# Context projections of a cross-attention moved into a scan of eight steps, and two layers' convolution taps loaded by broadcast DMA

### What is the reference?

```
p = silu(ctx @ pre_w1) @ pre_w2;  h = concat([p, x])          # 64 + 256 positions, width 128
for l in range(4):                                            # Mamba layers
    xi, z = split(rmsnorm(h, norm_w[l]) @ in_proj_w[l].T)     # 256 channels each
    xi = silu(causal_conv4(xi, conv_w[l]) + conv_b[l])
    dt, Bm, Cm = split(xi @ x_proj_w[l].T);  dt = softplus(dt @ dt_proj_w.T + dt_proj_b)
    hs[t] = exp(dt*A) * hs[t-1] + dt * Bm * xi                # 16 states per channel
    h = h + ((sum_s hs*Cm + xi*D) * silu(z)) @ out_proj_w[l].T
x = rmsnorm(h)[:, 64:]
x = attn(ln1(x), ln1(x), Wq1, Wk1, Wv1, Wo1) + x              # 16 heads of 64
x = attn(ln2(x), ctx,    Wq2, Wk2, Wv2, Wo2) + x              # ctx: 64 positions of width 96
x = geglu_ff(ln3(x)) + x
```

### What was edited?

The context's work leaves the attention phase and goes into the first six steps of the scan, as one product (`context(c)`) and one evacuation on ScalarE (`context_out(c)`) a step: two for the keys, two for the values, two for G. G goes to HBM in step 6 and comes back in the second phase. The weights of the self-attention, loaded in step 3 before, come in step 6, as their buffers hold the context's weights until then. The taps of layers 2 and 3 come by a broadcast DMA into the place of the folded weights, so that their fold reads SBUF and TensorE spreads only those of layers 0 and 1. On VectorE `drive(U, 3)` now stands ahead of `gate(U - 1, 1)`.

```diff
@@ sync, first phase
-            sp.dma_start(rows[0:L, :], dram["cw"]).then_inc(taps_in, 16)
+            sp.dma_start(rows[0:2, :], dram["cw"][0:2]).then_inc(taps_in, 16)
...
                 sp.dma_start(ip[:, l, 0:DI], dram["ip"][l][:, 0:DI]).then_inc(front_in[l], 16)
+                if l >= 2:
+                    sp.dma_start(cw[:, l], dram["taps"](l)).then_inc(front_in[l], 16)
...
-                elif f + 1 == L:
+                if f == 0:
+                    sp.dma_start(wq[0:CD, :], dram["wk2"]).then_inc(wk2_in, 16)
+                if f == 1:
+                    sp.dma_start(wk[0:CD, :], dram["wv2"]).then_inc(wv2_in, 16)
+                if f == 2:
+                    sp.dma_start(wv[:], dram["wq2"]).then_inc(wq2_in, 16)
+                if f == STEPS - 2:
+                    for part in range(2):
+                        sp.wait_ge(ctx_out, ctx_outs(5 + part))
+                        sp.dma_start(dram["g"][part], gT[part][:]).then_inc(g_stored, 16)
+                    sp.wait_ge(g_stored, 16 * 2)
                     for dst, src in dram["later"]:
                         sp.dma_start(dst, src).then_inc(later_in, 16)
@@ scalar, first phase
+            def context_out(c):
+                act.wait_ge(ctx_done, c + 1)
+                if c < 2:
+                    nc.scalar.activation(kT[c], psP[0][:], ACT.Copy, scale=QSCALE).then_inc(ctx_out, 1)
+                elif c < 4:
+                    nc.scalar.activation(vT[:, (c - 2) * CTXW:(c - 1) * CTXW], psP[0][:], ACT.Copy).then_inc(ctx_out, 1)
+                else:
+                    dst = gT[c - 4][:].rearrange("p (b a e s) -> p a b e s", b=B, a=HALF, e=2)
+                    for e in range(2):
+                        nc.scalar.activation(dst[:, :, :, e, :], psP[e][:].rearrange("p (a b s) -> p a b s", b=B, s=SC),
+                                             ACT.Copy).then_inc(ctx_out, 1)
...
-                for i in (3, 5, 6, 2, 7, 8):
+                for i in (3, 5, 6):
+                    decay(U, i)
+                if 1 <= U <= NCTX:
+                    context_out(U - 1)
+                for i in (2, 7, 8):
                     decay(U, i)
                 square(f)
@@ vector, first phase
             def fold(l):
-                dve.wait_ge(taps_spread, l + 1)
-                dve.wait_ge(front_in[l], 16)
...
+                if l < 2:
+                    dve.wait_ge(taps_spread, l + 1)
+                    dve.wait_ge(front_in[l], 16)
+                    taps = psB[l][:].rearrange("p (k e) -> p k e", e=DI)
+                else:
+                    dve.wait_ge(front_in[l], 16 * 2)
+                    taps = cw[:, l]
...
                 if U > 0:
+                    drive(U, 3)
                     gate(U - 1, 1)
-                if U > 0:
-                    drive(U, 3)
                 scan(U, 2)
@@ tensor, first phase
+            def context(c):
+                pe.wait_ge(proj_evac, (c + 2) * NU)
+                pe.wait_ge((wk2_in, wv2_in, wq2_in)[c // 2], 16)
+                if c >= 4:
+                    pe.wait_ge(ctx_out, ctx_outs(2))
+                for i in range(HALF):
+                    cols = slice((c % 2 * HALF + i) * P, (c % 2 * HALF + i + 1) * P)
+                    out = slice(i * B * SC, (i + 1) * B * SC)
+                    if c < 4:
+                        last = nc.tensor.matmul(psP[0][:, out], (wq, wk)[c // 2][0:CD, cols], ctxT[:], start=True, stop=True)
+                    else:
+                        for e in range(2):
+                            half = slice(e * DH, (e + 1) * DH)
+                            last = nc.tensor.matmul(psP[e][:, out], wv[half, cols], kT[c - 4][half, out],
+                                                    start=True, stop=True)
+                last.then_inc(ctx_done, 1)
...
             in_x(0, 1)
-            spread_taps(2)
             x_proj(0)
             in_z(0, 0)
             in_z(0, 1)
-            spread_taps(3)
             dt_proj(0, 0)
             dt_proj(0, 1)
 
-            pe.wait_ge(folded, L)
+            pe.wait_ge(folded, 2)
             for g in SELECTED:
                 spread(g)
...
                     for i in range(3, NP - 2):
+                        if i == NG + 2 and U < NCTX:
+                            context(U)
                         reduce(U, i)
@@ attention phase, tensor (keys_out, g_out on ScalarE and values_out on VectorE go with them)
-                    context_kv(wk2, 0, bR)
-                    context_kv(wk2, 1, bW)
-                if h == HEADS + 2:
-                    pe.wait_ge(ctx_act, 1)
-                    context_kv(wv2, 0, bR)
-                    pe.wait_ge(ctx_act, 2)
-                    context_kv(wv2, 1, bW)
-                if h == HEADS + 5:
-                    pe.wait_ge(ctx_dve, 2)
-                    context_g(0)
-                if h == HEADS + 7:
-                    pe.wait_ge(ctx_act, 4)
-                    context_g(1)
@@ build
+        def taps(l):
+            s = ins["cw"][l:l + 1].rearrange("a k e -> a (k e)").broadcast_to([P, DC * DI])
+            return s.rearrange("p (k e) -> p k e", e=DI)
```

More of the change, by code:

```diff
@@ L85, in heads_of_first, with mamba_phase @@
             big[:, 2 * n:3 * n].rearrange("p (t e) -> p t e", e=INNER))
-def mamba_phase(nc, H, X, XN, vec, eye, ones, ctxT, wq, wk, big, dram):
+NCTX = 6
+CTXW = HALF * B * SC
+def mamba_phase(nc, H, X, XN, vec, eye, ones, ctxT, wq, wk, wv, vT, big, dram):
     ctx = ExitStack()
@@ L156, in mamba_phase @@
         heads_done, heads_evac = sem("heads_done"), sem("heads_evac")
+        wk2_in, wv2_in, wq2_in = sem("wk2_in"), sem("wv2_in"), sem("wq2_in")
+        ctx_done, ctx_out, g_stored = sem("ctx_done"), sem("ctx_out"), sem("g_stored")
         block = ctx.enter_context(nc.Block())
@@ L164, in seq, with ctx_outs @@
             return H[:, U % B, :]
+        kT = [t[:].rearrange("p b s -> p (b s)") for t in (X, XN)]
+        gT = (wq, wk)
+        def ctx_outs(c):
+            return min(c, 4) + 2 * max(c - 4, 0)
         def drives(U, i):
@@ L519, in fold @@
             def fold(l):
-                dve.wait_ge(taps_spread, l + 1)
-                dve.wait_ge(front_in[l], 16)
-                nc.vector.tensor_tensor(cw[:, l], ip[:, l, 0:DI].unsqueeze(1).broadcast_to([P, DC, DI]),
-                                        psB[l % 2][:].rearrange("p (k e) -> p k e", e=DI), ALU.mult).then_inc(folded, 1)
+                if l < 2:
[5 more added lines that the diff above has]
+                    taps = cw[:, l]
+                nc.vector.tensor_tensor(cw[:, l], ip[:, l, 0:DI].unsqueeze(1).broadcast_to([P, DC, DI]), taps,
+                                        ALU.mult).then_inc(folded, 1)
             def gate(U, h):
@@ L667, in spread_taps @@
             def spread_taps(l):
-                if l >= 2:
-                    pe.wait_ge(folded, l - 1)
                 for b in range(2):
-                    last = nc.tensor.matmul(psB[l % 2][:, b * BANK:(b + 1) * BANK], eye[:, l:l + 1].broadcast_to([P, P]),
+                    last = nc.tensor.matmul(psB[l][:, b * BANK:(b + 1) * BANK], eye[:, l:l + 1].broadcast_to([P, P]),
                                             rows[:, b * BANK:(b + 1) * BANK], start=True, stop=True)
@@ L695, in use @@
                 return psP[q % 2]
+            def context(c):
[14 more added lines that the diff above has]
+                last.then_inc(ctx_done, 1)
             def rms(f):
                 bank = use(f, U_RMS)
+                if 2 <= f <= NCTX + 1:
+                    pe.wait_ge(ctx_out, ctx_outs(f - 1))
                 pe.wait_ge(sq_ready, f + 1)
@@ L770, in out_proj @@
                     pe.wait_ge(proj_evac, min(U + 2, STEPS) * NU)
+                    if 4 <= U < NCTX:
+                        pe.wait_ge(ctx_out, ctx_outs(U + 1))
                     if U == STEPS - 1:
@@ L863, in _, with attention_phase @@
             out_proj(STEPS - 1, 1)
-def attention_phase(nc, H, X, XN, eye, ones, ctxT, vec, wq, wk, wv, wo, big, load, ca, ff, out):
+def attention_phase(nc, H, X, XN, eye, ones, vec, wq, wk, wv, big, load, ca, ff, out):
     ctx = ExitStack()
@@ L883, in bank @@
             return ctx.enter_context(nc.psum_tensor("at_" + name, [P, BANK], fp32))
-        wq2, wk2, wv2, wo2 = ca
+        wo, G, vT, wo2 = ca
         wp, wf = ff
@@ L896, in attention_phase @@
         oT = sb("oT", [P, 2, PAIRS, S])
-        kT, vT = sb("kT", [P, PAIRS, B * SC]), sb("vT", [P, PAIRS, B * SC])
-        G = sb("G", [P, B, PAIRS, 2, SC])
         VW = sb("VW", [P, B, PAIRS, P])
@@ L941, in vw_act @@
         def vw_act(r):
-            return 7 + r + max(r - 1, 0)
+            return 1 + r + max(r - 1, 0)
         def vw_dve(r):
-            return 3 + min(r, 1)
+            return 1 + min(r, 1)
         def gate_bank(b, two):
@@ L1087, in output @@
                 last.then_inc(wo_done, 1)
[L1089 to L1104, removed]
             def context_vw(r):
@@ L1131, in cscores @@
```

(47 more changed lines are left out.)

### What did one profiled run look like?

One profiled execution on the slowest core, in us unless ns is written; L12 is line 12 of the kernel. 1 busy time (PEld: TensorE's weight loads), 2 busy tenths in 40 slices (PEclk: granted clock), 3 DMA queues, 4 the chain that ended last, 5 costly groups with the idle time before them and its releaser, 6 DMA issues. The chain is left out here.

```text
span 421.0 us, 5315 instructions; the slowest of 8 cores (419.4 to 421.0 us)
## 1 busy us (share of the span) xinstructions
PE 379.0 (90%) x1654; PEld 249.6 (59%) x1654; DVE 344.1 (82%) x376; ACT 274.1 (65%) x634; POOL 290.8 (69%) x190
## 2 busy tenths in 40 slices
PE   8985998998998998998998987898999999988996
PEld 4543565665665665665665665685566666646675
DVE  2269999999999999999999999993657856567814
ACT  4498398498498498498498588443664447435543
POOL 2057899998999999999999999682433434413300
PEclk9965999999999999999999998999999999999999
DMA  5178098079199598088089088003400000000000
GB/s 115 30 189 256 5 249 267 6 180 301 43 223 271 207 210 288 7 223 276 4 191 259 6 213 235 2 0 84 167 0 2 0 2 2 0 2 0 2 0 25
DMA packets 21787, 47.82 MB, mean 114 GB/s; under 512 B 3032, under 2 KB 11836, under 8 KB 21760
## 3 DMA queue, kind: packets, MB, share of 16 engines
q1 hardware_dynamic: 21760, 47.50, 41.0%
HBM read 46.90 MB, written 0.59 MB: 113 GB/s over the span
## 5 line engine op out<-in xcount | busy, mean ns | idle before, releaser
L298 POOL TENSOR_TENSOR hs<-hs,Cb 128x960 f32<-128x960 f32 (+1 forms) x96 | 180.3, 1901 | 14.2 <-DVE hs L580 12.8
L762 PE MATMUL psY<-hs,eye 128*128 128x320 f32 (+1 forms) x512 | 141.8, 427 | 0.0
L580 DVE TENSOR_TENSOR_SCAN hs<-dA,psB 128x960 f32<-128x960 f32 (+1 forms) x72 | 130.4, 1837 | 0.1
L762 PEld LDWEIGHTS psY<-hs,eye 128*128 128x128 f32 x512 | 97.8, 193 | 37.7 <-issue 3.4
L426 ACT ACTIVATE dA<-dt,A 128x319 f32<-128x319 f32 x184 | 86.3, 546 | 0.0
L560 DVE TENSOR_TENSOR psB<-Bb,psV 128x960 f32<-128x960 f32 (+1 forms) x70 | 67.7, 996 | 0.2
L975 POOL TENSOR_TENSOR pr<-pr,rinv 128x512 f32<-128x512 f32 x32 | 33.3, 1042 | 47.3 <-DVE rinv L1474 47.3
L286 POOL TENSOR_TENSOR dB<-Bb,dtu 128x960 f32<-128x960 f32 x24 | 53.2, 2215 | 2.3 <-DMA Bb<-bc_rows 2.3
L580 DVE TENSOR_TENSOR_SCAN hs<-psB,dB 128x960 f32<-128x960 f32 x24 | 51.6, 2148 | 0.0
L1327 ACT ACTIVATE pr<-at_S,nmax 128x256 f32<-128x256 f32 x64 | 29.7, 472 | 19.5 <-DVE nmax L1468 19.5
L708 PE MATMUL psP<-xn,big 128*128 128x320 f32 x128 | 36.5, 437 | 4.2 <-issue 4.2
(11 more groups left out here) (194 smaller groups left out, 525.6 us busy)
## 6 DMA issues: line engine op xcount, KB each, us to landing
Bb<-bc_rows SPq DMA_DIRECT2D x38, 480.0 KB, 8.4
Cb<-bc_rows SPq DMA_DIRECT2D x30, 480.0 KB, 12.2
Cb<-bc_rows SPq DMA_DIRECT2D x10, 384.0 KB, 10.3
Bb<-bc_rows SPq DMA_DIRECT2D x7, 160.0 KB, 9.3
big<-in_ip SPq DMA_DIRECT2D x8, 128.0 KB, 4.0
wq<-in_wq SPq DMA_DIRECT2D x2, 512.0 KB, 10.4
wo<-in_wo SPq DMA_DIRECT2D x2, 512.0 KB, 12.1
Cb<-bc_rows SPq DMA_DIRECT2D x6, 160.0 KB, 13.1
```

Source lines behind the costliest of these rows:

```text
L298: nc.gpsimd.tensor_tensor(hs[:, r, 0:n, t0:], hs[:, r, 0:n, t0:], Cb[:, U % 2, n0:n0 + n, t0:], ALU.mult).then_inc(z_done, 1)
L580: nc.vector.tensor_tensor_scan(hs[:, (U * NP + i) % HRING, 0:n].rearrange("p n t -> p (n t)"), decays, drive, 0.0, ALU.mult, ALU.add).then ...
L762: last = nc.tensor.matmul(psY[:, t0:T], eye[:], hs[:, (U * NP + i) % HRING, m, t0:], start=False, stop=(n0 + m == NS - 1))
```

### What were the times without the change?

| | before |
|---|---|
| median of 3 runs | 422.85 us (422.18 to 422.87) |
| profiled execution, its own time | 422.84 us |
| its span on the slowest core | 421.0 us |
| PE / DVE / ACT / POOL busy | 379.0 / 344.1 / 274.1 / 290.8 us |
| granted TensorE clock, mean of the core | 0.975 |

### What did the forecast say?

TensorE was taken to pace the second sequence's heads, VectorE and GpSimd the scan. Savings of 5.3 and 1.8 us, scan net zero, less 0.2 us, made 6.9 us: 422.85 to about 416.0 us, range 412.5 to 419.8.

### What happened to the run time?

Change in run time: -1.4%.

The changed kernel takes 416.79 us (median of 4 runs, 416.08 to 418.06), against 422.71 us for the kernel before on the same chip: ratio 0.986, interval 0.9846 to 0.9874. It is 5.9 us faster.

The account below looks back on a forecast made before the run.

Parts of the forecast that it names:

- The main cause: Second sequence's heads in attention: 6.2 us of context products leave TensorE's list, 0.9 us taken back, 5.3 us saved.
- the prologue: Before the first scan: two tap spreads of 1.88 us leave TensorE's list, ScalarE then binds, 1.8 us saved.
- the DMA queue: Stores of G and late weights stand ahead of step 7's rows in the queue: 0.2 us lost.
- net zero: Scan turns: moved drive of 1.16 us covers the added 1.1 us product; some steps gain 0.3 us, some lose it.
- The feared loss of 9 us: Scan: normalise a full microsecond late in six steps, step 7's B rows 3 us late; about 425 us; slower given 0.04.

### Why was the prediction right in its size, and where it was not?

The prediction was 416.0 us (412.5 to 419.8), faster; measured were 416.79 us. The main cause is the one forecast: with the context's products gone from TensorE's list beside the heads, that phase is 5.5 us shorter. But the closeness of the sum owes something to luck: the prologue gave more than was counted, the scan and the DMA queue took what had been put at nothing or nearly so.

**The main cause: context products taken off TensorE's list in the attention phase.** The prediction held that TensorE paces the heads of the second sequence and that 6.2 us of products would go, worth 5.3 us. The stretch from the 17th to the last row maximum fell from 37.72 to 32.25 us, 5.47 us. With the products alone put back, unread, it was 36.92 us and a typical core (the median span of single cores) 4.55 us slower; with the evacuations alone put back 32.54 us and the kernel no slower. So it is TensorE's time and not the evacuations', as predicted. The size of the whole was right within 0.2 us; of the 5.47 us the products alone account for 4.67 and the evacuations alone for 0.29, and 0.5 us show only where both stand together.

**The prologue: right in mechanism, too small.** The prediction counted 1.8 us for two tap spreads off TensorE's list, held back by ScalarE. ScalarE does bind now: the first scan waits 0.61 us for its decays. But it holds back less than was counted. From ScalarE's second evacuation of u, behind which the first tap spread used to stand, to the first scan it now takes 8.62 to 8.64 us on every core, against 11.55 us on six cores before: 2.9 us less. TensorE's two spreads were 3.8 us of that way, and its B rows' spread had also waited 0.55 us for VectorE to fold the last taps. Set against each other core by core, the first scan starts 2.2 to 3.9 us sooner, as the cores reach this point at different times. With the taps alone changed a typical core gained 2.2 us at the end.

On the other two cores before (0 and 3) the way took 11.92 and 12.21 us. There the granted clock fell from 1.00 to 0.50 in the midst of the B rows' spread (at 24.5 us on core 0), which took 5.45 us on core 0 and 3.51 us on the six. On core 4 of the changed kernel the clock fell at 24.9 us, when the spread was over. The stretches with their granted clock (third number from the end), first two of the kernel before, core 0, then one of the changed, core 4:

```profile
7.40:24.50 17.10, 17.02 (x53) 8.83 (x52) 5.43 (x5) 8.72 (x16) 1.94 (x3) 1.00 0.26 67
24.50:41.50 17.00, 10.78 (x23) 6.70 (x22) 15.96 (x13) 15.35 (x37) 11.38 (x7) 0.50 0.91 260
```

```profile
24.90:38.50 13.60, 4.39 (x8) 2.83 (x9) 13.10 (x11) 11.98 (x30) 10.80 (x5) 0.50 1.00 266
```

About 0.7 us of the 2.9 us is given back in the first step: ScalarE's exponentials are late for one scan (a new wait of 0.43 us), and the wait for psY, TensorE's sum of the states, ahead of VectorE's first gate operation grew on six of eight cores, from 1.05 to 1.17 us on core 4 and from 0.96 to 1.81 us on core 0.

**The scan: "net zero" is the step that missed.** At the turn of each scan step VectorE multiplies psY, TensorE's sum, by the gate and makes one more drive for the scan. The prediction put the drive of 1.16 us first, to hide a product of 1.1 us, and set a gain of 0.3 us in some turns against losses in others. The hiding is real and large: with the gate back ahead of the drive VectorE waited 1.0 us at four gates and 1.4 us at two, 6.9 us in all, and a typical core was 5.05 us slower. The gains were not there. The wait of 0.30 us for psY, on which the gains rested, came from one turn of core 0; its other turns, and on core 4 this one too, had a gap of 0.12 us, and the new order has 0.13 us ahead of the drive instead, so nothing was to be won. The losses were: 0.22 us up to the normalise of step 6, 0.46 us up to that of step 7 and 0.26 us from there to the final one, on the cores that wait for no rows. With all context work left out the first two were gone on every core at the usual clock and the third on all but one, and a typical core was 0.95 us faster than the changed kernel, so that is what the scan charges for it. That it is the two parts of G, whose products and evacuations fall in the late steps, is argued from their place and was not tried alone.

**The DMA queue: 0.2 us counted, 0.3 to 1.1 us on half of the cores.** The prediction put 0.2 us on the stores of G and the late weights, which stand ahead of step 7's rows. In the last step GpSimd waited 0.34 to 1.09 us for C rows on four of eight cores, where before no core waited, and their last step is longer by as much (35.27 to 36.01 us against 34.91 us on the other four). On core 4 the B rows are asked for 3.2 us behind the store of their source, where 1.5 us passed before:

```profile
237.86 0.33 SPq L216 DMA_DIRECT2D bc_rows<-F  x1
241.09 2.06 SPq L227 DMA_DIRECT2D Bb<-bc_rows  x4
```

The four cores that wait are the ones on which this gap has grown (2.3 to 4.2 us); on the others it is 1.5 us as before. This points to the late weights, asked for at 233.5 to 234.9 us on core 4, 3 to 4 us ahead of that store. It does not settle the cause: with the taps alone changed, and no weights in the queue there, two cores of eight waited as well (1.03 and 0.22 us), and with the context work left out three of six waited and only one lost time by it. The feared loss of 9 us did not come near.

**The sum.** For a typical core: 5.5 us in the attention phase and 2.2 us in the prologue, less about 1 us in the scan, is 6.7 us; measured were 6.5 us (420.15 to 413.65). The prediction had 5.3, 1.8 and nothing, less 0.2 us for the queue, 6.9 us. The time by the slowest of eight cores fell by 5.9 us. The cores of one execution now lie from 412.4 to 414.8 us, and which is last depends on events of the order of 1 us, such as a wait for C rows or a stretch at half clock around the last scan step. With the taps alone these hid most of the gain: typical core 2.2 us faster, the kernel only 0.8 us (ratio 0.9981, 0.9968 to 0.9994).

### What carries over to other kernels?

Work that nothing waits for belongs in the stage in which its engine isn't the pace, even if that engine is 93% busy there: about 6 us of TensorE's products cost 1 us in a scan paced by VectorE and GpSimd, and 5.5 us beside heads paced by TensorE. Where the added work falls just ahead of a hand-over, look for an instruction of the waiting engine that doesn't need the result and put it first; here this one swap was worth 5 us. Read a wait over all its occurrences before counting on it: one row with 0.30 us stood for turns of 0.12 us. And where the metric is the slowest of eight cores, look for losses that only some cores have: the three slowest here were three of the four that waited for C rows.

### What did the runs show of the hardware?

In the last step the VectorE operation on H and rs, both in SBUF, ran at the head of the final normalise and was not limited by its own work. Timelines of GpSimd and VectorE, core 4 of the changed kernel, 257 to 266 us, and the same operation on core 4 before:

```profile
259.10 5.54 POOL L323 TENSOR_TENSOR hs<-hs,Cb 128x768 f32<-128x768 f32 x3
...
261.36 1.60 DVE L634 SCALAR_TENSOR_TENSOR X<-H,vec,rs 128x256 f32<-128x256 f32 x1
```

```profile
261.73 1.01 DVE L587 SCALAR_TENSOR_TENSOR X<-H,vec,rs 128x256 f32<-128x256 f32 x1
```

Its like took 0.48 us at 291.10 us, when GpSimd was between operations. Here it ended at 262.96 us, just behind the end of GpSimd's second product (259.10 + 2 x 1.85 = 262.8 us); before it took 1.01 us and ended as close behind such a boundary (262.74 against 258.87 + 3.69 = 262.56 us). The same holds on all eight cores of both kernels: the operation takes 0.77 to 1.89 us and ends 0.16 to 0.19 us behind the end of a GpSimd product. The Trainium skill, "SBUF — State Buffer", section "Who interferes with whom", says that a VectorE instruction with two SBUF inputs contends with a GpSimd instruction that reads SBUF, and that the port pair they share is an exclusive lock; both rows agree. So the end of such an operation is set by GpSimd's products: on core 4 it began 0.37 us sooner than before and ended 0.22 us later, as GpSimd's products stood 0.23 us later (259.10 against 258.87 us) behind the wait for C rows.

The granted clock fell to 0.50 (1.2 GHz) for 13.7 or 17.1 us on every core of both kernels, beginning between 21.5 and 27 us. On two cores of the kernel before and three of the changed one this began in the spread of the B rows, on the others behind it. Ahead of 270 us it fell once more for 3.4 us, beginning between 245 and 264 us, and on two cores of the changed kernel twice. In the rows above TensorE's records fill 17.02 of the 17.10 us ahead of the first fall, so by them it was not idle before it. The Trainium skill, "TensorE: Matmul & The Clock Gate", section "What's actually happening", gives 1.2 GHz for an idle array and 2.4 GHz for a busy one. The two levels agree with the 0.50 and 1.00 of these stretches; that the first fall followed an idle array these rows do not bear out.
